# A mixture-of-experts stage that multiplies sorted token tiles by their own expert only

## The diff under test

Each of the 4,096 pairs of a token and one of its two experts gets a place in a list sorted by expert, each expert's part padded to whole tiles of 128 rows, 39 tiles at most. The places are computed on TensorE and VectorE ahead of layer-0 attention (`counts_of_experts`, `places_of_tokens`). During that attention GpSimd scatters the normalized rows into DRAM in 32 indirect DMAs. The expert stage then goes through the 39 tiles: load rows, transpose, four up matmuls in plain FP32 with weights that a DMA fetches for each tile by the expert number read into a register, Gelu in four pieces of 128x128, four down matmuls, move and store; 32 indirect DMAs gather the rows back, and VectorE adds them with their gates. The shares of quantized weights and of batches are no longer interleaved with expert work: the weights' are done beside the layer-0 projection, those of batches 0 to 2 after the tiles, one after another.

```diff
-UPB = 3
-UP_FREE, ROWS_FREE, DOWN_FREE = UPB, 2, TB + 1
+MT = (2 * B * T + E * (P - 1)) // P
+XG = 4
+WUPS = 4
+NG = -(-MT // XG)
...
+        sorted_x = nc.dram_tensor("sorted_x", [MT * P, D], F32).ap()
+        sorted_y = nc.dram_tensor("sorted_y", [MT * P, D], F32).ap()
...
+        xg = [cut(i * XG * D, XG * D).rearrange("p (j d) -> p j d", d=D) for i in range(2)]
+        y_sb = [cut((2 + i) * XG * D, XG * D).rearrange("p (j d) -> p j d", d=D) for i in range(2)]
+        xg_t = [cut(8 * XG * D + i * P, P) for i in range(4)]
+        hid_t = [cut((6 + i) * XG * D, U) for i in range(2)]
+        y_back = cut(0, 2 * NT * D).rearrange("p (k t d) -> p k t d", k=2, t=NT)
...
+        SHARES = (0, 1, 2, 3, 4, 5, MID + 2, 6, 7, 8, 9, 10, MID + 7, 16)
+        def all_batches(eng, batch_share):
+            with eng.Fori(0, B - 1) as b:
+                for p in SHARES:
+                    batch_share(b, p)
             batch_share(B - 1, 0)
...
+            sp.wait_ge(s_const, 1)
+            sp.dma_start(sorted_x.rearrange("(p r) d -> p r d", p=P),
+                         zero[:].unsqueeze(1).to_broadcast([P, MT, D])).then_inc(s("cleared"), 16)
+            def load_experts():
+                sp.dma_start(wdn[:], a["w_down"]).then_inc(s_w["experts"], 16)
+            def expert_tiles():
+                def load_tiles(g):
+                    n = min(XG, MT - g * XG)
+                    if g >= 2:
+                        sp.wait_ge(s("xg_turned"), (g - 1) * XG)
+                    sp.dma_start(xg[g % 2][:, 0:n], sorted_x[g * XG * P:(g * XG + n) * P]
+                                 .rearrange("(j p) d -> p j d", p=P)).then_inc(s_xg[g % 2], 16)
+                def load_up(j):
+                    if j >= WUPS:
+                        sp.wait_ge(s("gelued"), UT * (j - WUPS + 1))
+                    e = sp.value_load(owner_i[0:1, j:j + 1], min_val=0, max_val=E - 1)
+                    sp.dma_start(wup[:, j % WUPS], a["w_up"][:, bass.ds(e, 1)].rearrange("p e u -> p (e u)")
+                                 ).then_inc(s_up[j % WUPS], 16)
+                sp.wait_ge(s("owned"), 1)
+                sp.wait_ge(s("scattered"), 16 * 2 * NT)
+                load_tiles(0)
+                for j in range(WUPS):
+                    load_up(j)
+                load_tiles(1)
+                for g in range(NG):
+                    if g + 2 < NG:
+                        load_tiles(g + 2)
+                    for j in range((g + 1) * XG, min((g + 2) * XG, MT)):
+                        load_up(j)
+                    n = min(XG, MT - g * XG)
+                    sp.wait_ge(s("y_moved"), g * XG + n)
+                    sp.dma_start(sorted_y[g * XG * P:(g * XG + n) * P].rearrange("(j p) d -> p j d", p=P),
+                                 y_sb[g % 2][:, 0:n]).then_inc(s_ys[g % 2], 16)
...
+            def scatter(i):
+                t, k = i // 2, i % 2
+                pool.indirect_dma_start(out=sorted_x, out_offset=bass.IndirectOffsetOnAxis(place_i[:, k, t:t + 1], 0),
+                                        in_=xn_all[:, t], in_offset=None).then_inc(s("scattered"), 16)
+            def gather_back():
+                for i in range(2):
+                    pool.wait_ge(s_ys[i], 16 * ((NG + 1 - i) // 2))
+                for b in range(B):
+                    for t in range(TB * b, TB * (b + 1)):
+                        for k in range(2):
+                            pool.indirect_dma_start(
+                                out=y_back[:, k, t], out_offset=None, in_=sorted_y,
+                                in_offset=bass.IndirectOffsetOnAxis(place_i[:, k, t:t + 1], 0)
+                            ).then_inc(s_back[b], 16)
...
+                        for i in range(max(SCATTERS * (k + 1), 0), min(SCATTERS * (k + 2), 2 * NT)):
+                            scatter(i)
...
+                    gather_back()
...
+            quantized_weights()
+            def move_tile(j):
+                act.wait_ge(s("xg_turned"), j + 1)
+                if j >= 4:
+                    act.wait_ge(s("up_mm"), j - 3)
+                act.activation(xg_t[j % 4], ps[6 + j % 2][:, 0:P], ACT.Copy).then_inc(s("xg_moved"), 1)
+            def gelu_tile(j):
+                act.wait_ge(s("up_mm"), j + 1)
+                if j >= 2:
+                    act.wait_ge(s("down_mm"), j - 1)
                 for u in range(UT):
-                    g = e * UT + u
...
+                    at = slice(u * P, (u + 1) * P)
+                    act.activation(hid_t[j % 2][:, at], ps[j % 2][:, at], ACT.Gelu,
+                                   bias=wup[:, j % WUPS, U + u:U + u + 1]).then_inc(s("gelued"), 1)
+            for i in range(MT + 1):
+                if i < MT:
+                    move_tile(i)
+                if i >= 1:
+                    gelu_tile(i - 1)
+            all_batches(act, batch_share)
...
+                dve.wait_ge(s("pv_done", 0), NCH)
+                dve.wait_ge(s_w["w_rows"], 16 * 5)
+                dve.wait_ge(s("w_pad"), 2)
+                block_scales(wq_rows, nb, step)
+                grid_cells(wq_rows, nb, step)
+                grid_values(hidden_of(0), nb, step)
...
+            def places_of_tokens():
+                total, padded, end, base = (counts[:, i] for i in range(4))
+                tiled, whole = (counts_i[:, i] for i in range(2))
+                dve.wait_ge(s("counted"), 1)
+                link(dve.tensor_reduce(total, ps[2][:, 0:NT * E].rearrange("p (t e) -> p e t", e=E), AX_X, ALU.add))
+                link(dve.tensor_scalar(tiled, total, float(P - 1), None, ALU.add))
+                link(dve.tensor_scalar(whole, tiled, 7, 7, ALU.logical_shift_right, ALU.logical_shift_left))
+                link(dve.tensor_copy(padded, whole))
+                sums = owner[:, 0:E]
+                link(dve.tensor_tensor(sums, upto[:], padded.unsqueeze(1).to_broadcast([P, E, E]), ALU.mult))
+                link(dve.tensor_reduce(end, sums, AX_X, ALU.add))
+                link(dve.tensor_tensor(base, end, padded, ALU.subtract))
+                link(dve.tensor_tensor(place[:], ps[7][:, 0:NT * E].rearrange("p (t e) -> p t e", e=E),
+                                       base.unsqueeze(1).to_broadcast([P, NT, E]), ALU.add))
+                for k in range(2):
+                    link(dve.tensor_tensor(top[:, k], top[:, 2 + k], place[:], ALU.mult))
+                link(dve.tensor_reduce(place_f[:], top[:, 0:2], AX_X, ALU.add))
+                dve.tensor_copy(place_i[:], place_f[:]).then_inc(s("placed"), 1)
+                link(dve.tensor_tensor(owner[:], starts[:].unsqueeze(2).to_broadcast([P, MT, E]),
+                                       end.unsqueeze(1).to_broadcast([P, MT, E]), ALU.is_ge))
+                link(dve.tensor_reduce(owner_f[:], owner[:], AX_X, ALU.add))
+                dve.tensor_scalar(owner_i[:], owner_f[:], float(E - 1), None, ALU.min).then_inc(s("owned"), 1)
...
+            largest_two()
+            places_of_tokens()
             attend(0)
+            quantized_weights()
             project(0)
+            def move_result(j):
+                g = j // XG
+                dve.wait_ge(s("down_mm"), j + 1)
+                if g >= 2:
+                    dve.wait_ge(s_ys[g % 2], 16 * (g // 2))
+                dve.tensor_copy(y_sb[g % 2][:, j % XG], ps[4 + j % 2][:, 0:D]).then_inc(s("y_moved"), 1)
+            for i in range(MT):
+                move_result(i)
             dve.wait_ge(s("added", 0), B)
-            dve.sem_inc(s("down_read"), DOWN_FREE)
+            def combine(b):
+                dve.wait_ge(s_back[b], 16 * 2 * TB)
+                for k in range(2):
+                    if k == 1:
+                        dve.wait_ge(s("combined"), (2 * b + 1) * TB)
+                    for t in range(TB * b, TB * (b + 1)):
+                        dve.scalar_tensor_tensor(x[:, t], y_back[:, k, t], tops[:, 3 + k, t:t + 1], x[:, t],
+                                                 ALU.mult, ALU.add).then_inc(s("combined"), 1)
+                dve.wait_ge(s("combined"), 2 * (b + 1) * TB)
             dve.sem_inc(s("batch_free"), 1)
-            dve.wait_ge(s_w["bias_qk"], 16)
...
+            dve.wait_ge(s_w["small"], 16 * len(SMALL))
+            for b in range(B - 1):
+                combine(b)
+                for p in SHARES:
+                    batch_share(b, p)
+            combine(B - 1)
+            batch_share(B - 1, 0)
...
+            def counts_of_experts():
+                pe.wait_ge(s_const, 3)
+                pe.wait_ge(s("chose"), 1)
+                pe.wait_ge(s("v_done", 0), B)
+                picked = chosen[:].rearrange("p t e -> p (t e)")
+                pe.matmul(ps[7][:, 0:NT * E], before[:], picked, start=True, stop=False, skip_group_check=True)
+                for t in range(1, NT):
+                    pe.matmul(ps[7][:, t * E:NT * E], onesb[:], picked[:, 0:(NT - t) * E], start=False,
```

(110 more changed lines are left out.)

150 lines of the change are left out of this document (50 added, 100 removed).

## The program it belongs to

```python
D, U, E, TOP_K = 128, 512, 8, 2              # tokens: 4 x 512

def _L0_ffn_ref(x, w_up, w_down, b_up, b_down, w_router):
    logits = jnp.einsum('bsd,ed->bse', x, w_router)
    top_vals, top_idx = jax.lax.top_k(logits, TOP_K)
    router_weights = jax.nn.softmax(top_vals, axis=-1)
    up = jnp.einsum('eud,bsd->bseu', w_up, x) + b_up
    h = jax.nn.gelu(up, approximate=False)
    down = jnp.einsum('edu,bseu->bsed', w_down, h) + b_down
    sel = jnp.take_along_axis(down, top_idx[..., None], axis=2)
    return jnp.einsum('bskd,bsk->bsd', sel, router_weights)

def _L1_ffn_ref(x, w_gate, w_up, w_down):    # fp4_linear quantizes both operands in blocks of 16
    gate = fp4_linear(x, w_gate)
    y = fp4_linear(x, w_up)
    return fp4_linear(jax.nn.silu(gate) * y, w_down)

xn = _layernorm(x)
x = x + _L0_attn_ref(xn, ...) + _L0_ffn_ref(xn, ...)    # causal attention, 16 heads of 8
xn = _layernorm(x)
x = x + _L1_attn_ref(xn, ...) + _L1_ffn_ref(xn, ...)    # attention in a window of 32
```

## Baseline

| | before |
|---|---|
| time, median of 3 runs | 686.03 us (682.0 to 687.18) |
| span of the profiled execution | 683.0 us |
| its own time | 683.0 us |
| PE busy | 611.9 us (90%) |
| DVE busy | 404.5 us (59%) |
| ACT busy | 317.2 us (46%) |
| POOL busy | 97.5 us (14%) |
| DMA queues | 33.58 MB, mean 49 GB/s |
| expert stage, from the first quantization of layer-1 weights to the last addition of a batch share | 270.64 to 515.03 us |

### One profiled run, no edit

How to read it: one execution, slowest core, us unless ns; L and a number is a source line. 1 busy time by engine, 2 the same in 40 slices (tenths; PEclk the granted TensorE clock), 3 DMA queues, 4 the chain that set the end, 5 groups by cost and what they waited for, 6 DMA issues and landing times.

```text
span 683.0 us, 13951 instructions
## 1 busy us (share of the span) xinstructions
PE 611.9 (90%) x4745; PEld 435.5 (64%) x4745; DVE 404.5 (59%) x922; ACT 317.2 (46%) x546; POOL 97.5 (14%) x325
## 2 busy tenths in 40 slices
PE   2284899999999989999999999999995886998996
PEld 2271345555555456899988998998894553655554
DVE  7946678777777312511838564854667669455542
ACT  1051245656666731453556456344731363444453
POOL 8600112112112100000000000000001212223220
PEclk9985579999999995999999999999997996999999
DMA  6025412122121010000001000000021112222202
GB/s 224 0 76 187 169 53 61 49 69 63 46 68 36 3 33 1 1 1 0 1 1 48 1 0 23 23 0 0 23 92 35 50 59 81 74 72 80 87 13 62
DMA packets 18662, 33.58 MB, mean 49 GB/s; under 512 B 1656, under 2 KB 13760, under 8 KB 18368
## 3 DMA queue, kind: packets, MB, share of 16 engines
q1 hardware_dynamic: 18624, 33.08, 15.2%
HBM read 25.34 MB, written 7.34 MB: 48 GB/s over the span
## 4 chain that ended last, share of the span: by engine, by line
PE 76%; DVE 11%; DMA 6%; ACT 3%; issue 2%; SPq 1%; DVEq 0%; ACTq 0%
PE bank L1368 17%; PE bank L1258 8%; PE bank L1224 8%; PE bank L1211 7%; PE bank L1240 7%; DMA k_ring<-k_rows 5%; PE bank L1358 4%; PE bank L1360 4%; PE bank L1359 4%; PE bank L1172 3%; PE bank L1331 2%; PE bank L1144 2%; DVE mx L971 2%; PE bank L1329 1%; DVE rs L718 1%
## 5 line engine op out<-in xcount | busy, mean ns | idle before, releaser
L971 DVE TENSOR_REDUCE mx<-bank 128x3 f32<-128x480 f32 (+4 forms) x304 | 163.1, 568 | 78.8 <-PE bank L1211 74.0
L634 ACT ACTIVATE arena<-bank 128x512 f32<-128x512 f32 (+1 forms) x240 | 139.6, 590 | 113.4 <-PE bank L1211 110.5
L1224 PE MATMUL bank<-k_ring,q_ring 72*128 72x160 bf16 (+4 forms) x512 | 102.2, 290 | 30.1 <-DMA k_ring<-k_rows 14.9
L1368 PEld LDWEIGHTS bank<-wdn,arena 128*128 128x128 f32 x1024 | 119.2, 192 | 3.5
L1368 PE MATMUL bank<-wdn,arena 128*128 128x128 f32 x1024 | 119.9, 275 | 0.0
L681 ACT ACTIVATE arena<-bank,b_up 128x512 f32<-128x512 f32 x128 | 84.6, 689 | 61.9 <-PE bank L1360 61.7
L1240 PE MATMUL bank<-q_ring,k_ring 75*128 75x160 bf16 (+4 forms) x512 | 94.5, 273 | 2.8 <-ACT arena L634 2.1
L1224 PEld LDWEIGHTS bank<-k_ring,q_ring 72*128 72x128 bf16 x512 | 38.6, 103 | 90.1 <-DVE mx L971 44.8
L1258 PE MATMUL bank<-arena,v_aug 128*32 128x160 f32 (+4 forms) x1024 | 78.5, 384 | 0.9 <-ACT arena L634 0.8
L1211 PE MATMUL bank<-mask_q,identb 128*128 128x256 bf16 (+3 forms) x240 | 76.5, 319 | 0.0
L1054 DVE SCALAR_TENSOR_TENSOR x<-bank,gates,x 128x128 f32 (+1 forms) x128 | 37.6, 349 | 65.7 <-PE bank L1368 63.9
(11 more groups left out here) (191 smaller groups left out, 724.4 us busy)
## 6 DMA issues: line engine op xcount, KB each, us to landing
q_ring<-q_rows SPq DMA_DIRECT2D x32, 288.0 KB
k_ring<-k_rows SPq DMA_DIRECT2D x32, 288.0 KB
wdn<-in_w_up SPq DMA_DIRECT2D x1, 2048.0 KB, 8.9
wdn<-in_w_down SPq DMA_DIRECT2D x1, 2048.0 KB, 8.2
q_rows<-parts SPq DMA_DIRECT2D x15, 128.0 KB
k_rows<-parts SPq DMA_DIRECT2D x5, 384.0 KB, 2.6
q_rows<-arena SPq DMA_DIRECT2D x9, 128.0 KB
k_rows<-arena SPq DMA_DIRECT2D x3, 384.0 KB, 7.0
```

What stands on the lines that cost most here:

```text
L634: act.activation(probs[n][k % 2][:, f, 0:w], banks[(k * nf + f) % len(banks)][:, 0:w], ACT.Exp, scale=SCALE).then_inc(s("exped", n), 1)
L971: ins = dve.tensor_reduce(dst, bank[:, at:at + count * w].rearrange("p (a w) -> p a w", w=w), AX_X, ALU.max)
L1224: pe.matmul(bank[:, at:at + w], q_ring[0:KR, r, h, P * t:P * (t + 1)], k_ring[0:KR, r, h, hi - w:hi], start=(i == 0), stop=False, skip_gro ...
L1368: ins = pe.matmul(ps[4 + e % 2][:, t * D:(t + 1) * D], arena[:, (e % 2) * UT + u, t * P:(t + 1) * P], wdn[:, e * UT + u], start=(u == 0), ...
```

## Measured

The kernel now needs 2.8% more time.

| | before | after |
|---|---|---|
| time, median of 4 runs each | 686.13 us (682.0 to 687.18) | 699.47 us (697.04 to 702.35) |
| ratio, 95% interval | | 1.0283 (1.0179 to 1.0387) |
| span of the profiled execution, its own time | 683.0 us, 683.0 us | 695.3 us, 697.04 us |
| PE busy | 611.9 us | 513.0 us |
| mean granted TensorE clock | 0.930 | 0.826 |

The medians lie 13 us apart, 1.9%; the ratio of 1.0283, 2.8% or some 19 us, compares fast executions alone, and three of the four executions before lie more than 1.5% above the fastest one of that kernel (674.53 us, among later ones). The forecast was 738 us (700 to 785), 52 us more than before: the direction held, the size did not. 699.47 us lies 0.5 us under the range, and a quarter of the forecast change was there.

A forecast was written before the change was run, and what follows sets the result against it. TensorE was taken to bound the old 244 us stage; the new one sums to 3 + 113 + 14 + 11 + 153 = 294 us, 50 more. 686 + 50 + 5 = 741, shaded to 738 us for quicker tiles, range 700 to 785.

The forecast's parts named there:

- What bounds the stage, and what the change exposes: Expert stage: TensorE bounds it, busy 243 of 244 us; batch shares, hidden before, stand alone at 51 us each, 153 us.
- the additions of three batches: After the tiles: VectorE adding expert outputs for three batches was to take 11 us.
- 4 us a batch for the clock: Batch shares: with TensorE mostly idle its clock would probably fall, making each share 4 us longer.
- VectorE's part of a share: Batch shares: VectorE work of 30 us in each, without the adding of expert outputs.
- Last store and first gathers: Between tiles and batch shares: the last store and the first eight gathers add about 14 us.
- The tiles: Expert stage: 39 tiles at 2.9 us each, 113 us, against 244 us for the stage before.
- 0.8 us a tile: Tiles: allowance for register read, weight loads and hand-overs, on top of TensorE's 2.1 us, giving 2.9 us.
- the 3 us that the quantization of weights should expose: Beside the layer-0 projection: quantizing weights overlaps it, with 3 us left exposed.
- The way by which the prediction let the kernel become faster: Tiles at 2.1 us (82 us), shares 42 us each: stage 236 us, about 680 us; over 1% faster given 0.12.
- The front: Before the expert stage: no saving forecast, only about 3 us more for placing tokens and perhaps 2 for scatters.
- Placing and scatters: Around layer-0 attention: placing tokens delays it by about 3 us net, GpSimd's scatters cost perhaps 2.
- the sum of 741 us: Whole kernel: 686 us before, plus 50 for the expert stage and 5 for placing and scatters.

## Afterwards

### Why the prediction was wrong in size and right in direction

The main cause of the outcome is that the batch shares (layer-1 layernorm, projections and quantized feed-forward part of three batches) lost the expert work that hid them. Before, the shares and the expert work together took 244.8 us with TensorE busy throughout. After, the sorted tiles take 86.9 us, the last store and the first gathers 15.6, and the shares with the additions of expert outputs 164.4 us one after another with TensorE 42% busy: 266.9 us, 22 more. The proof is one cut made in both kernels: with 91% of the columns left out of VectorE's multiplication and quantization of the hidden values, the kernel before did not change (ratio 0.996, interval 0.989 to 1.003), while the new one went from 1.028 to 0.990 of the kernel before, some 26 us, and from the end of one share to the next it took 45.6 instead of 54.8 us.

Step by step:

- **What bounds the stage, and what the change exposes: right.** The prediction said that TensorE bounds the stage at 243 of 244 us and that shares of 51 us would stand alone on the path, 153 us and 164 with the additions. Measured: 164.4 us. That the two agree to half a microsecond is luck: a share without its additions took 52.3 us, three of them 157, and the additions of three batches 7 us where 11 were allowed. It also said that the clock would fall there; it was granted at 0.60, and pairs of gate and up matmuls came every 3.4 us. With extra matmuls that nobody reads, placed in TensorE's waits, the clock was 0.97, the pairs came every 2.13 us, and the new kernel went from 1.028 to 1.006 of the kernel before, some 15 us. The prediction had 4 us a batch for the clock; with the extra matmuls a share and its additions took 49.5 us instead of 54.8, 5 us less. VectorE's part of a share, forecast at 30 us, was 30.0 us (32.3 with the additions).
- **Last store and first gathers: right, a little short.** 14 us forecast, 15.6 measured: a store that lands 4.5 us after the last tile, then eight gathers that GpSimd issues 1.25 us apart (0.94 us each and 0.30 us between).
- **The tiles: the term that failed.** The prediction took TensorE's 2.1 us and added 0.8 us a tile for the register read, the weight loads and the hand-overs, 113 us in all, 116 with the 3 us that the quantization of weights should expose. Measured: 2.05 us a tile, 86.9 us from the end of the projection to the last tile moved, 29 us less. No row stood behind the 0.8 us. TensorE was busy 73.95 us in the 77.95 us from the first to the last tile moved. With a constant in place of the register read the same 38 tiles took 76.7 us, less of a change than unchanged tiles show between profiles (77.95 to 83.2 us). With 35 of the 39 loads of up weights left out they took 71.6 us, TensorE busy 71.15, so the loads cost 6.3 us, 0.17 us a tile, in the new kernel's profile and up to 0.3 us in others; these are single profiles. The queue runs two tiles ahead (transpose of tile i, up matmuls of i-1, down matmuls of i-2), so ScalarE's 1.14 us and the hand-overs lie beside matmuls. The rates of the kernel before, 0.117 us a record and 18 records, 2.1 us, already covered everything: undisturbed, a tile takes 1.90 us, as neighbouring groups overlap, and the loads bring that to 2.05. The way by which the prediction let the kernel become faster had named tiles at TensorE's rate, with 82 us; it needed shares of 42 us as well, and they took 52.
- **The front: overlooked, 16 us in the profiled executions.** The prediction had 5 us more, 3 for placing the tokens and 2 for the scatters. The stretch to the end of the layer-0 projection became 11.1 us shorter. The change also takes away GpSimd's split of the up weights, at 15.5 to 28.0 us, and the sum had no term for that. In that time two VectorE operations on 12 columns of the layernorm chain took 3.11 and 8.66 us instead of 0.17, each until the GpSimd instruction beside it ended, and TensorE waited 15.2 us for normalized rows; in the new kernel it waits 3.8 us there. With the split cut in pieces and moved into attention, and the load of the down weights behind it, but nothing of the sorting, the kernel before took 0.982 (0.969 to 0.995) of its time, and the copy of the logits came at 39.75 us instead of 54.69.
- **Placing and scatters: forecast at 5 us, hardly seen.** From the copy of the logits to the first copy of row maxima inside attention the new kernel takes 23.45 us (39.14 to 62.59) and the kernel with nothing but the split moved 22.55 us, so placing costs about 1 us. The places are ready at 48.0 us, and the chain runs elsewhere: through the stores of projected rows and a load of k rows that was issued at 47.56 us and took 8.90 us. During attention, from the first to the last copy of row maxima, 155.93 us passed, with the scatters beside it, against 156.54 us before. The lead is 12.6 us at the first of these copies and 13.2 at the last; what brings it down to 11.1 lies in the projection, with the quantization of weights beside it: TensorE is busy 35.0 us of 39.9 there, at a granted clock of 0.80, and was 35.2 us of 37.8 before, at 0.82. That clock differs from one execution to the next: in a profile of the kernel before with an edit only behind this stretch it was 0.92, and against that one the lead at the end of the projection is 6.9 us.

With 29 us too many in the tiles, 16 at the front, and 3 us too few in the gathers, the shares and layer-1 attention together, the sum of 741 us becomes 699 us, which is what was measured. So the two errors pointed the same way. Against a kernel before without the obstructing split, the expert rework alone costs about 5% (1.0283/0.982).

The Trainium skill, page "SBUF — State Buffer", section "Who interferes with whom", tells that VectorE and GpSimd share one pair of SBUF ports as an exclusive lock: a VectorE operation in a two-port mode, or with two SBUF inputs while GpSimd reads SBUF, waits for the whole GpSimd instruction that holds it. This case's trace agrees: the TENSOR_TENSOR and the TENSOR_SCALAR took 3.11 and 8.66 us and ended with GpSimd's instructions.

Left open: why some loads of up weights landed 1 us later in one profile than in another. That profile's tiles took 83.2 us instead of 77.95: TensorE waited 1.90 and 2.02 us for two loads, and after each the clock fell, so that eight records took 1.92 us instead of 1.06.

### What to carry to other kernels

When work is taken off the engine that bounds a stage, list what was hidden behind it and cost that as a chain of its own, with the clock that a mostly idle TensorE gets; here 158 us saved in expert work came back as 164 us of shares and 16 of store and gather. For the work that remains on a full engine with a queue running ahead, start from the rate of the rows, and add for register reads, loads and hand-overs only what a row shows on the path; here 0.8 us a tile was allowed and the loads cost 0.17 to 0.3. And read what the diff takes away from the other engines too: a short VectorE operation whose duration is many times its usual one, beside a long GpSimd instruction, is a cost that goes with that instruction.

### What the runs showed of the hardware that was not expected

- A VectorE operation on 12 columns (0.17 us alone) took 8.66 us beside a GpSimd TENSOR_TENSOR of 8.81 us, and 3.11 us beside a GpSimd CAST of 3.60 us; with those instructions cut in pieces and moved, and a 2 MB load with them, the kernel was 1.8% quicker (0.5 to 3.1%).
- Useless matmuls made a kernel quicker: granted clock 0.60 to 0.97 in the stage, four FP32 records of 352 columns 2.71 to 1.42 us, 15 us of 699 in all.
- A wait of 1.90 us inside an otherwise full TensorE stretch was followed by some 4 us at a granted clock of 0.60, eight down records taking 1.92 us instead of 1.06. In the profile without such waits, the longest being 1.0 us, the clock stayed at 1.00.
- A register read on TensorE's queue for each tile could not be seen in the time (76.7 us for 38 tiles without it, 77.95 to 83.2 with it). 35 weight loads of 258 KB, at a DMA share of 0.60, cost 6.3 us in one pair of profiles, and up to 11.6 us in others.
